# Router logits computed with the router as the stationary operand and 256 tokens moving, in a fused graph-attention and mixture-of-experts kernel

**Profiler page.** One profiled execution on the slowest core, in us unless ns is written; L12 is line 12 of the kernel. 1 busy time (PEld: TensorE's weight loads), 2 busy tenths in 40 slices (PEclk: granted clock), 3 DMA queues, 4 the chain that ended last, 5 costly groups with the idle time before them and its releaser, 6 DMA issues.

```text
span 709.2 us, 11439 instructions
## 1 busy us (share of the span) xinstructions
PE 695.5 (98%) x4062; PEld 604.1 (85%) x4062; DVE 507.6 (72%) x961; ACT 341.7 (48%) x636; POOL 342.4 (48%) x334
## 2 busy tenths in 40 slices
PE   6989999999999999999999999999999999999998
PEld 5668888888888888888888888888989999999998
DVE  6996676767677688777868887876888554474745
ACT  3666444444534353443534444343456945565562
POOL 3859475754837456662757457374665500000000
PEclk9999999999999999999999999999999999999999
DMA  8201101120111102011111201122032722222111
GB/s 267 40 24 34 53 19 45 34 78 30 32 44 64 60 20 74 25 54 44 35 61 33 90 19 30 46 68 86 16 112 96 268 91 88 77 90 76 61 45 46
DMA packets 32073, 45.70 MB, mean 64 GB/s; under 512 B 3984, under 2 KB 17040, under 8 KB 32016
## 3 DMA queue, kind: packets, MB, share of 16 engines
q1 hardware_dynamic: 32016, 44.97, 19.8%
HBM read 31.33 MB, written 13.63 MB: 63 GB/s over the span
## 4 chain that ended last, share of the span: by engine, by line
PE 91%; DVE 3%; issue 2%; POOL 2%; DMA 1%; ACT 0%; SPq 0%; DVEq 0%; POOLq 0%
PE attn_ps L637 14%; PE attn_ps L639 14%; PE attn_ps L638 14%; PE score_ps L637 12%; PE score_ps L639 12%; PE score_ps L638 12%; DVE ring L1185 1%; POOL pT_lo L574 1%; PE max_ps L637 1%; PE max_ps L639 1%; PE max_ps L638 1%; PE qr_ps L770 1%; PE qr_ps L772 1%; PE qr_ps L771 1%; PE shift_ps L637 1%
## 5 line engine op out<-in xcount | busy, mean ns | idle before, releaser
L574 POOL TENSOR_TENSOR pT_lo<-ring,pT_hi 128x512 fp32r<-128x512 f32 x163 | 211.6, 1304 | 199.7 <-ACT ring L996 199.6
L995 ACT ACTIVATE pT_hi<-ring 128x512 fp32r<-128x512 f32 x169 | 106.2, 628 | 239.9 <-DVE ring L1299 219.3
L1185 DVE SCALAR_TENSOR_TENSOR ring<-edges_sb,score_ps 128x512 f32<-128x512 uint8 x169 | 115.6, 684 | 108.9 <-PE score_ps L639 100.6
L637 PE MATMUL score_ps<-qT_hi,xnT_hi 128*128 128x512 f32 (+1 forms) x470 | 168.2, 358 | 1.8 <-DVE ring L1185 1.3
L639 PE MATMUL score_ps<-qT_hi,xnT_lo 128*128 128x512 f32 (+1 forms) x470 | 166.1, 353 | 0.0
L638 PE MATMUL score_ps<-qT_lo,xnT_hi 128*128 128x512 f32 (+1 forms) x470 | 165.5, 352 | 0.0
L637 PE MATMUL attn_ps<-pT_hi,xn_hi 128*128 128x512 f32 (+1 forms) x364 | 142.0, 390 | 1.6 <-POOL pT_lo L574 1.6
L639 PE MATMUL attn_ps<-pT_hi,xn_lo 128*128 128x512 f32 (+1 forms) x364 | 136.8, 376 | 0.0
L638 PE MATMUL attn_ps<-pT_lo,xn_hi 128*128 128x512 f32 (+1 forms) x364 | 136.7, 376 | 0.0
L996 ACT ACTIVATE ring<-ring 128x512 f32<-128x512 f32 x169 | 104.0, 616 | 0.0
L637 PEld LDWEIGHTS score_ps<-qT_hi,xnT_hi 128*128 128x128 f32 x470 | 88.3, 188 | 17.3 <-issue 4.5
(11 more groups left out here) (203 smaller groups left out, 1036.8 us busy)
## 6 DMA issues: line engine op xcount, KB each, us to landing
edges_sb<-in_edges SPq DMA_DIRECT2D x26, 256.0 KB, 2.7
xhatT_out<-r_sb SPq DMA_DIRECT2D x26, 256.0 KB, 2.4
edges_sb<-in_edges SPq DMA_DIRECT2D x13, 320.0 KB, 2.9
x<-in_x SPq DMA_DIRECT2D x13, 256.0 KB, 2.8
x_out<-x SPq DMA_DIRECT2D x13, 256.0 KB, 2.1
qT_hi<-xhatT_out SPq DMA_DIRECT2D x13, 256.0 KB, 2.7
qT_lo<-xhatT_out SPq DMA_DIRECT2D x13, 256.0 KB, 3.0
ring<-x_out SPq DMA_DIRECT2D x13, 256.0 KB, 5.1
```

What stands on the lines that cost most here:

```text
L574: g.tensor_tensor(pT_lo[:, h % 3], slot(h), pT_hi[:, h % 3], ALU.subtract).then_inc(probs_split, 1)
L637: pe.matmul(out_ps, lhs[0], rhs[0], start=start, stop=False)
L995: a.activation(pT_hi[:, h % 3], slot(h), ACT.Exp, scale=1 / TINY).then_inc(exp_hi_out, 1)
L1185: v.scalar_tensor_tensor(out=slot(s), in0=edges_here, scalar=1.0, in1=score_ps[s % 2][:], op0=ALU.subtract, op1=ALU.add).then_inc(masked, 1)
```

**Old kernel.**

- median of 3 runs: 710.57 us
- the profiled execution: 711.04 us, its span 709.2 us
- TensorE (PE) busy: 695.5 us, 98%
- VectorE (DVE) busy: 507.6 us, 72%
- ScalarE (ACT) busy: 341.7 us, 48%
- GpSimd (POOL) busy: 342.4 us, 48%
- share of TensorE in the chain that ended last: 91%
- TensorE waiting for another engine in the whole span: 5.7 us for a DMA at the start, 5.1 us besides
- logits matmuls, 128 moving columns (L790): 52, 285 ns each in the mean
- logits matmuls, 64 moving columns (L792): 52, 244 ns each in the mean
- granted TensorE clock: 1.00

**Reference program.**

```python
    x = x + _L0_gnn_ref(_layernorm(x, axis=-1), adj, L0_gnn_Wq, L0_gnn_Wk, L0_gnn_Wv)
    x = x + _L0_ffn_ref(_layernorm(x, axis=-1)[None], L0_ffn_router_w, L0_ffn_w1, L0_ffn_b1, L0_ffn_w2, L0_ffn_b2)[0]
    ...
        logits = jnp.einsum('th,eh->te', x, router_w)
        probs_full = jax.nn.softmax(logits, axis=-1)
        probs, idx = jax.lax.top_k(probs_full, K)
        ...
        keep = pos < CAP
```

**Change tried.**

`logits` takes the router's two parts as weights (128 columns, high and low side by side) and 256 tokens as moving data, so that its result is expert by token. ScalarE copies this to SBUF (`copy_logits`) in unit 12 of the half. Two transposes (`turn_logits`) in unit 0 of the next half give the layout token by expert that `take_logits` reads. `ranks` and `gate_ranks` go from units 0 and 1 to 2 and 3, one load and two splits of the feed-forward weights come later, and in the feed-forward part the order of a few steps changes.

```diff
--- before.py
+++ after.py
@@ -49,8 +49,8 @@
     POOL_SHIFTS = (4, 6, 8, 10)
     CHUNKS = (0, 5, 9, UNITS)
     CHUNK = 5
-    W1_HI_AT = tuple(WIDE * UNITS + u for u in (9, 11, 12, UNITS + 3))
-    W1_LO_AT = tuple(WIDE * UNITS + u for u in (10, 12, UNITS, UNITS + 4))
+    W1_HI_AT = tuple(WIDE * UNITS + u for u in (9, 11, UNITS + 2, UNITS + 4))
+    W1_LO_AT = tuple(WIDE * UNITS + u for u in (10, 12, UNITS + 2, UNITS + 4))
     ROUTE = 6
     assert TILES == 2 * UNITS and WIDE % 2 == 0 and D == 256 and W == 512 and F % B == 0 and FP == 4
 
@@ -189,6 +189,12 @@
         hidden_ps = [score_ps[0][:], score_ps[1][:], max_ps[:], shift_ps[:]]
         y_ps = attn_ps
         last_y_ps = hidden_ps[0:2]
+
+        logitsT_ps, logits_ps = (route_ps[:, i * B:(i + 1) * B] for i in range(2))
+
+        def logitsT_sb(c):
+
+            return xhat[:, 0] if c <= 10 else slot(ALL)[:, 0:B]
 
         def prep_ps(u):
 
@@ -270,6 +276,8 @@
         xhat_turned = sem("xhat_turned")
         router_hi_out = sem("router_hi_out")
         router_split = sem("router_split")
+        logitsT_ready = sem("logitsT_ready")
+        logitsT_copied = sem("logitsT_copied")
         logits_ready = sem("logits_ready")
         logits_taken = sem("logits_taken")
         route_seq = sem("route_seq")
@@ -420,7 +428,7 @@
 
             def load_w1(p):
                 if p == 2:
-                    sp.wait_ge(xhat_turned, 10)
+                    sp.wait_ge(logits_ready, 10)
                 else:
                     sp.wait_ge(masked, ALL - UNITS + CHUNKS[min(p, 2) + 1])
                 sp.dma_start(w1nat[p], w1T_in[:, p * B:(p + 1) * B].rearrange("(k p) f -> p k f", p=P)).then_inc(w1_in[p], 16)
@@ -784,13 +792,18 @@
 
             def logits(c):
                 pe.wait_ge(router_split, c + 1)
+                for k in range(KC):
+                    if k == KC - 1:
+                        pe.matmul(logitsT_ps[0:E], rwT[:, k, 0:E], rT_lo[:, k], start=False, stop=False)
+                    mm = pe.matmul(logitsT_ps, rwT[:, k], rT_hi[:, k], start=(k == 0), stop=(k == KC - 1))
+                    if k < KC - 1:
+                        pe.matmul(logitsT_ps[0:E], rwT[:, k, 0:E], rT_lo[:, k], start=False, stop=False)
+                mm.then_inc(logitsT_ready, 1)
+
+            def turn_logits(c):
+                pe.wait_ge(logitsT_copied, c + 1)
                 for t in range(2):
-                    toks = slice(t * P, (t + 1) * P)
-                    for k in range(KC):
-                        pe.matmul(route_ps[:, t * 2 * E:(t + 1) * 2 * E], rT_hi[:, k, toks], rwT[:, k],
-                                  start=(k == 0), stop=False)
-                        mm = pe.matmul(route_ps[:, t * 2 * E:t * 2 * E + E], rT_lo[:, k, toks], rwT[:, k, 0:E],
-                                       start=False, stop=(k == KC - 1))
+                    mm = pe.transpose(logits_ps[:, t * P:(t + 1) * P], logitsT_sb(c)[:, t * P:(t + 1) * P], ident[:])
                 mm.then_inc(logits_ready, 1)
 
             def ranks(i):
@@ -865,10 +878,12 @@
                     logits(g)
                 if u == 12 and b == HALVES:
                     turn_xhat(g)
+                if u == 0 and 4 <= b <= HALVES:
+                    turn_logits(b - 4)
                 if s == ALL + 3:
                     hidden(0, 1)
                 i, at = batch_in(b)
-                if u == 0 and i is not None and at == 2:
+                if u == 2 and i is not None and at == 2:
                     ranks(i)
                 if s >= DEPTH and not boundary:
                     values(s - DEPTH)
@@ -913,25 +928,26 @@
                         mm.then_inc(hidden_used, half)
 
             last = len(BATCHES) - 1
+            logits(10)
             hidden(0, 2)
-            logits(10)
+            turn_logits(10)
             hidden(0, 3)
             for t in range(2):
                 attention(12, t)
             for b in range(GROUPS_OF_QUERIES - 1):
                 for p in range(FP):
                     hidden(b + 1, p)
-                if b == 3:
-                    ranks(2)
+                if b in (3, 6):
+                    turn_logits(11 if b == 3 else 12)
                 if b in (1, 4):
                     turn_xhat(11 if b == 1 else 12)
                 if b in (2, 5):
                     logits(11 if b == 2 else 12)
-                if b == 7:
-                    ranks(last - 1)
                 if b == 10:
                     ranks(last)
                 output(b)
+                if b in (3, 7):
+                    ranks(2 if b == 3 else last - 1)
             last_output(GROUPS_OF_QUERIES - 1)
 
         @block.scalar
@@ -1003,7 +1019,7 @@
             def sums_hi(blk):
 
                 at_least(act, xhatT_stored, 32 * 2 * blk)
-                at_least(act, logits_ready, 2 * blk)
+                at_least(act, logitsT_ready, 2 * blk)
                 for k in range(KC):
                     act.wait_ge(attn_freed, KC * (2 * blk + 1) + k + 1)
                     copy(o_wide[0][:, k], o_sum[:, k]).then_inc(o_hi_out, 1)
@@ -1016,6 +1032,7 @@
             def normalise(c):
                 act.wait_ge(norm2_ready, c + 1)
                 at_least(act, xhat_turned, c)
+                at_least(act, logits_ready, min(c, 11))
                 if c == 10:
                     act.wait_ge(w1_split, 3)
                 for t in range(2):
@@ -1025,8 +1042,14 @@
             def router_hi(c):
                 act.wait_ge(xhat_turned, c + 1)
                 at_least(act, xhatT_stored, 32 * c)
-                at_least(act, logits_ready, c)
+                at_least(act, logitsT_ready, c)
                 copy(rT_hi, rT_ps).then_inc(router_hi_out, 1)
+
+            def copy_logits(c):
+                act.wait_ge(logitsT_ready, c + 1)
+                if c > 10:
+                    act.wait_ge(w2_split, FP)
+                copy(logitsT_sb(c), logitsT_ps).then_inc(logitsT_copied, 1)
 
             def router_exps(i):
                 start, end = BATCHES[i]
@@ -1069,6 +1092,8 @@
                 i, at = batch_in(b)
                 if u == 7 and i is not None and at == 0:
                     router_exps(i)
+                if u == 12 and group_in(b) is not None and b < HALVES:
+                    copy_logits(group_in(b))
                 if s in W1_HI_AT:
                     w1_hi(W1_HI_AT.index(s))
 
@@ -1111,8 +1136,11 @@
                         w2_hi(p)
                     if b == 0 and p == 1:
                         last_sums_hi()
+                        copy_logits(10)
                     if p > 0:
                         hidden_hi(b, p - 1)
+                if b in (3, 6):
+                    copy_logits(11 if b == 3 else 12)
                 if b in (0, 2):
                     normalise(11 if b == 0 else 12)
                 if b in (2, 5):
@@ -1330,7 +1358,7 @@
             def take_logits(c):
                 i, at = divmod(c, PAIRS)
                 dve.wait_ge(logits_ready, c + 1)
-                both_parts = route_ps[:, 0:4 * E].rearrange("p (t h e) -> p t e h", t=2, h=2)
+                both_parts = logits_ps.rearrange("p (t h e) -> p t e h", t=2, h=2)
                 v.tensor_reduce(logits_sb[:, i % 2, 2 * at:2 * at + 2], both_parts, AX.X, ALU.add) \
                     .then_inc(logits_taken, 1)
 
@@ -1476,7 +1504,7 @@
                     if u == 8:
                         route_picks(i)
                 if at == 2:
-                    if u == 1:
+                    if u == 3:
                         gate_ranks(i)
                     if u == 6:
                         gate_kept(i)
@@ -1533,8 +1561,8 @@
                     sums_lo((b - 3) // 2)
                 if u == 11 and c is not None and b < HALVES:
                     router_lo(c)
-                if u == 12 and c is not None and b < HALVES:
-                    take_logits(c)
+                if u == 0 and 4 <= b <= HALVES:
+                    take_logits(b - 4)
                 for m in (12 + 2 * s, 13 + 2 * s) if s < 3 else [15 + s]:
                     if m < TILES:
                         statistics(m)
@@ -1578,8 +1606,8 @@
 
             router_lo(10)
             moments(11)
+            last_sums_lo()
             take_logits(10)
-            last_sums_lo()
             residual(12)
             dve.wait_ge(biases_in, 32)
             for b in range(GROUPS_OF_QUERIES):
@@ -1611,8 +1639,9 @@
                     route_ties(last - 1)
                     route_order(last - 1)
                     route_first(last - 1)
+                if b == 7:
+                    take_logits(12)
                 if b == 6:
-                    take_logits(12)
                     route_rest(last - 1)
                     route_ties2(last - 1)
                     route_order2(last - 1)
```

**After the run.** The edit hardly moved the run time (+0.32%).

| | before | after |
|---|---|---|
| median | 710.59 us (8 runs, 710.37 to 711.40) | 713.05 us (8 runs, 711.89 to 714.23) |
| ratio to before | | 1.0032, 95% interval 1.0023 to 1.0042 |
| span of the profiled execution | 709.2 us | 711.3 us |
| mean granted TensorE clock in the profile | 1.000 | 0.998 |
| TensorE busy | 695.5 us | 695.2 us |

The changed kernel is slower by 2.5 us. Of its eight runs six had a mean granted clock of 0.998 and took 712.84 to 714.23 us; two had 1.000 and took 711.89 and 712.48 us.

What follows compares the result with a forecast made beforehand. TensorE, busy for 98% of the span at full granted clock, was taken to bound the kernel. 710.6 - 2.4 (12 groups' gain) + 0.2 (thirteenth group) = 708.4 us, range 707.0 to 710.4.

Steps and rivals of the forecast that it cites:

- the new form saves about 0.2 us a group: Logits blocks: four products (0.48 us) replace eight (0.89 us), two transposes are added; 0.24 or 0.15 us gained per group.
- the thirteenth group: Start of the feed-forward part: copy behind other ScalarE work, gain eaten by a wait of some 0.3 us; +0.2 in the sum.
- ScalarE's copy is done 0.35 us before every turn: At half boundaries: copy (estimated 0.4 us) done by about 199.75, turn due near 200.1, so TensorE would not wait.
- The prediction's way to a slower kernel: Margin of 0.35 us missing at most boundaries: TensorE waits 0.4 us in each of 13 turns, 713.2 us; slower had chance 0.07.
- the work that moves has slack and costs nothing: The ranks and vector work moved to other units were said to have slack; no cost for them in the sum.
- 0.12 us for a product: In the logits: a product with 256 moving columns goes every 0.12 us, so the new form's four take 0.48 us.

**Why the prediction was wrong.**

**Forecast: the new form saves about 0.2 us a group.** Right for the ten groups of the attention part. A block of logits fell from 0.81 us, with 0.08 us behind it, to 0.47 us, two transposes took 0.14 us, and by the tenth group the changed kernel was 2.18 us ahead, 0.22 us a group. The sum added 0.2 us for the thirteenth group, for which it gave no source (a gain of 0.2 eaten by a wait of 0.3 is 0.1).

**Forecast: ScalarE's copy is done 0.35 us before every turn. This step failed.** The margin was read at one boundary between halves and taken for all. There it held (the copy ended 0.6 us ahead of the turn), and at the other eight of the first nine turns 0.3 to 1.5 us ahead. At the tenth, the boundary between the last two halves, no score product is left, so TensorE comes to the turn 1.4 us sooner, and VectorE has a routing step of 2.1 us in the unit before, which holds the shift, the exponentials behind it and so the copy. TensorE stood idle for 2.47 us, once, and in most runs (six of eight, by their mean clock) then worked on at half clock, which cost 1.47 us more on the spot. **This one wait is the main cause of the measured outcome:** with that single turn moved one unit later the kernel took 710.56 us instead of 713.05, at full clock in all runs; with the routing step moved away instead, the wait shrank to 1.06 us and the kernel took 710.88 us; and a wait of 2 us put into the kernel before at the same place made it 713.04 us against 710.83.

The prediction's way to a slower kernel (713.2 us) had the right kind of event, TensorE waiting for the copy, and the wrong shape, 0.4 us at each of 13 turns; that its figure lies near the measured 713.05 us is chance. Of the other twelve turns eleven found the copy done, and the one at the start of the feed-forward part waited 0.3 us, as forecast.

**What the clock adds.** In the trace the granted clock went from 1.00 to 0.50 behind the idle stretch. With ten unread products filling the idle time the turn came as late, the clock stayed at 1.00, and the kernel took 712.19 us, 1.0020 times the kernel before instead of 1.0032: about 0.9 us of the 2.5 is the clock, a size on which the intervals (1.0010 to 1.0029 and 1.0023 to 1.0042) leave doubt. The changed kernel's own runs point the same way: the two at a mean clock of 1.000 took 711.89 and 712.48 us, the six at 0.998 at least 712.84. The Trainium skill, in "TensorE: Matmul & The Clock Gate", section "HAM oscillation — how this bites in real kernels", says that idle gaps of TensorE bring its clock back down, so that the next work starts slow; this trace agrees in that (0.50 behind 2.47 us of idle). The runs add that it isn't sure to happen: with the wait of about 2 us in the kernel before, one run of five shows a lower mean clock (0.998).

**Forecast: the work that moves has slack and costs nothing. Also wrong, by the gain that was left.** Even without the wait the change gives nothing as it stands (710.56 against 710.83 us, ratio 0.9997, 0.9987 to 1.0006), where 2.2 us were forecast. About 0.7 us of the lead went between that boundary and the first output, most of it at two waits that the kernel before hasn't (0.22 us for VectorE's split of the attention sums, 0.25 us for a split of the exponentials). The split of the sums took 2.40 us instead of 1.28, beside a GpSimd split of weights that the change had moved there; this cause is argued from the trace and was not tried apart. About 0.6 us went in the feed-forward part, which takes 127.2 us instead of 126.5 between its first and twelfth output with shorter logits in it. There products of 256 columns go at 113.3 or 117.9 ns a piece, and with the turn later 720 of 1,056 went at the slow pace, where the kernel before has 480. The new order of that part doesn't explain it alone: the changed kernel as it stands has the same order, 528 at the slow pace and 126.3 us, so that none of its own loss came from there. With the feed-forward part in its old order, and the turn moved, that stretch took 126.53 us and the kernel 709.80 us, ratio 0.9986 (0.9977 to 0.9995): faster than before by 0.9 us. What sets the pace stays open; two transposes added there didn't bring the fast one. The prediction had taken 0.12 us for a product from two rows and missed that there are two paces; 240 more products at 4.6 ns each (1.1 us) outweigh what three blocks of logits gain.

**What to carry to other kernels.**

Check a hand-over through a second engine at every place where it happens, above all where the steady pattern ends: what TensorE has left to do before it needs the result, and what stands ahead of the copy in the helper's queue and in that of the engine that feeds it. On an engine that is otherwise never idle, one missed hand-over can cost as much as all the good ones bring (here a lead of 2.18 us became 2.11 us behind), and may take the clock down too. When a gain counts in tenths of a microsecond, change one part of the kernel at a time: here the kernel was faster than before only with the new form in the attention part and the old one behind it.

**What the runs showed of the hardware.**

- The same stream of weight load and 256-column product runs at two paces at full granted clock, 113.3 and 117.9 ns. In the feed-forward part each was kept for 48 products or more and changed only between kinds of product. The pattern was the same in the kernel before and in the one with its order of pieces put back (480 of 1,056 slow). In the new order it was 720 slow in three kernels and 528 in the changed kernel itself, whose TensorE instructions in that part are the same, so the order alone doesn't set it; two transposes added at one place didn't switch it as expected. The Trainium skill, in "TensorE: Matmul & The Clock Gate", section "Back-to-back issue gap", gives 262 cycles as the isolated gap of a product with 256 columns at full clock, an estimate of 109 ns; the measured 113.3 and 117.9 ns decide here.
- A drop of the granted clock behind an idle stretch comes in some executions of one kernel and not in others (six of eight by the mean clock of the run; only one of the eight has a timeline that shows the length of its idle stretch), and it goes with a wider spread: the eight runs of the changed kernel range over 2.3 us, those of the kernel before over 1.0 us.
- One VectorE operation on 128x384 elements with both inputs in SBUF (L1412, the routing step ahead of the critical boundary) took 1.60 us where its median of five is 0.55 us in the kernel before. There, too, the one at this place took 1.66 us. In all seven traces with the step at this place (1.60 to 1.66 us) GpSimd is splitting exponentials when it starts; with the step moved to 566 us, where GpSimd is idle, the same operation took 0.54 us. The split of the sums shows the same: its second operation, which starts while GpSimd works, takes 1.80 us, and 0.68 us in the kernel before. So some 1.05 us of the routing step that held the copy is time beside GpSimd; other VectorE operations keep their 0.68 us there, and no run separates the two engines.
